# Issuing the narrow convolution products of a graph network in pairs on the two column halves of TensorE's array

## The chip, the cores and the metric

The kernel runs on one core of a Trainium2 chip. The metric is the device time of one execution in microseconds (us), from the first to the last instruction of the core and what lies around that span. Several executions were timed; the profile is of one further execution.

## The reference, cut to what matters

The reference is four graph layers over 3,125 nodes and 103,125 edges, each with a residual addition and a layer norm. The change lies in the fourth layer alone, a graph convolution network (GCN) of three layers of widths 16, 64 and 16:

```
deg = segment_sum(ones(E), col); dinv = rsqrt(deg)
norm = dinv[row] * dinv[col]
def gcn_layer(h, W, b):
    h = h @ W
    return segment_sum(norm[:, None] * h[row], col) + b
h = relu(gcn_layer(x, W1, b1))      # 16 -> 64
h = relu(gcn_layer(h, W2, b2))      # 64 -> 64
out = gcn_layer(h, W3, b3)          # 64 -> 16
```

## The kernel before, in words

The first three layers (five passes over the edges) take the span's first 3,870 us or so, and the change doesn't touch them. They also write, into DRAM, a table `adj` of 60 blocks: the edges are cut into chunks of 128 sorted by target, the target nodes into windows of D = 5, and a pair of chunk and window is an *item* (1,440 items, 24 to a block). For every item `adj` holds, for each source node and each of the 5 targets, the number of edges, in bf16.

Summing over edges is then a matrix product. Nodes lie as 125 partitions by Q = 25 slots. A convolution (`CONVS`, three of them, L1100) first splits its node values, in fp32, into three bf16 parts side by side in `xs` (DVE, `split_nodes`, L1727 and L1729): 3 x 16 = 48 columns in the two narrow convolutions (the first and the third), 3 x 64 = 192 in the wide one (the second). It then goes through 15 groups of 4 blocks:

- SP loads the group's 3,000 KB of `adj` into one of four buffers `wide` (L608). The load of group n waits until the products of group n - 4 are done (`g_made`), also across convolutions, so four groups are loaded ahead of each convolution.
- PE multiplies (L1108): 25 matmuls, one for each slot, with the slot's 125 x (up to 128) piece of `xs` as weights and 480 columns of `wide` as the moving data, added up in one bank of PSUM (`wide_a`). With 192 columns there are 25 more, with the remaining 64 columns as weights, into `wide_b`. `Conv.m` and `Conv.extra` are these column counts (48 and 0, or 128 and 64).
- DVE runs five scans (five more for `wide_b`) over the 96 items (L1743): a running sum that starts anew where the window changes (`item_same`), into `sums_a` and `sums_b`.
- PE *folds* the group before (`fold`, L1090 and L1094): four fp32 matmuls (eight in the wide convolution) that transpose the sums and add the three parts, by the constant matrices `fold1`, `fold3` and `ident`. The fold of group g stands behind the products of group g + 1 in PE's order, and waits for its scans (`g_scanned`) and for ACT to have copied out the fold two before (`g_flat`).
- ACT copies the fold to SBUF (L823, `folded`, two buffers) and stores it to DRAM (`runs`, L825), 30 KB a group in the narrow convolutions and 120 KB in the wide one. Before it overwrites a buffer it waits for the store from it, two groups back.

When all 15 stores have landed, POOL gathers each window's last item (L699), and DVE and PE go on with the small products of the layer (L851, L862). Ahead of the first convolution DVE makes `fold1`, `fold3` and `item_same` (L1770 to L1774), the scaled node values (L1775) and their split.

Of the kernel before, what the change touches and what calls it, by code (L numbers as in the profile page):

```python
# [30 lines left out]
P = 128  # L31
N = 3125
E = 103125
F = 16
# [3 lines left out]
H3 = 64  # L38
Q = 25
PN = N // Q  # L40
# [25 lines left out]
D = 5  # L66
# [11 lines left out]
GC = GB * BI  # L78
NA = 4


def build(nc, x_in, src_in, dst_in, chunks_in, typ_in, attr_in, w_type, w_gru0, w_net1, b_net1, w_net2, w_gru1, w_rel1,
# [3 lines left out]
    ALU = mybir.AluOpType  # L86
# [4 lines left out]
    with ctx:  # L91
        def sb(name, shape, dt=f32):
            return ctx.enter_context(nc.sbuf_tensor(name, shape, dt))
# [30 lines left out]
        ident = sb("ident", [P, P])  # L124
# [137 lines left out]
        wide = [sb(f"wide{k}", [P, GB, Q, BI * D], bf16) for k in range(NA)]  # L262
        item_same = sb("item_same", [P, NIT], bf16)
        item_ws = sb("item_ws", [P, 1 + NIT])
        xs = sb("xs", [PN, Q, 3 * H3], bf16)
        fold3 = sb("fold3", [P, H3])
        fold1 = sb("fold1", [3 * F, F])
        sums_a = [sb(f"sums_a{k}", [P, GC, D]) for k in range(2)]
        sums_b = [sb(f"sums_b{k}", [H3, GC, D]) for k in range(2)]
        folded = [sb(f"folded{k}", [GI, GB, H3]) for k in range(2)]  # L270


        ps = ctx.enter_context(nc.psum_tensor("ps", [P, 8 * 512], f32))
# [15 lines left out]
        fill_ps = ps[:, 3584:3584 + FILL * PN].rearrange("p (q i d) -> p q i d", q=Q, i=FILL)  # L289
        keyed_ps = ps[:, 3584:3584 + 2 * GI].rearrange("p (a n) -> p a n", a=2)  # L290
        wide_a = [ps[:, 512 * k:512 * k + GC * D].rearrange("p (i d) -> p i d", d=D) for k in range(2)]
        wide_b = [ps[0:H3, 512 * (2 + k):512 * (2 + k) + GC * D].rearrange("p (i d) -> p i d", d=D) for k in range(2)]
        fold_ps = [ps[0:GI, 512 * (4 + k):512 * (4 + k) + GB * H3].rearrange("p (b f) -> p b f", b=GB) for k in range(2)]

        def slots_ps(p, g):
# [69 lines left out]
        class Pass:  # L365

            def __init__(self, table, index, sums, width, kind, sizes, banks, before, typed_w=None):
                self.table, self.index, self.sums, self.width = table, index, sums, width
                self.kind, self.sizes, self.banks, self.typed_w = kind, sizes, banks, typed_w
                self.ng = groups = len(sizes)  # L370
                self.first = [sum(sizes[:g]) for g in range(groups)]
                self.cx = sum(sizes)
                self.cp = C - self.cx
                self.is_typed = typed_w is not None and groups > 0
                b = before
                self.number = b.number + 1 if b else 0

                self.builds = self.number >= 3
                self.buffers = len(banks)
                assert 2 * groups % self.buffers == 0 and self.cx <= CX  # L380
                self.by_type, self.by_type_t = (by_type, by_type_t) if self.number else (by_type0, by_type0_t)
                self.blocks = self.number * NB
                self.steps = self.number * NI
                self.split_no = (b.split_no if b else 0) + (1 if groups else 0)
                self.got_at = b.got_at + NI * b.cp * 16 if b else 0
                self.hot_at = b.hot_at + (16 * NI if b.number else 0) if b else 0
                self.code_at = self.number * 16 * NI
                self.pick_at = b.pick_at + NB * b.ng if b else 0
                self.type_at = b.type_at + (NB * b.ng if b.is_typed else 0) if b else 0
                self.net_at = b.net_at + (NB * NG if b.kind == "matvec" else 0) if b else 0  # L390
                self.attr_at = b.attr_at + (NI if b.kind == "matvec" else 0) if b else 0
# [10 lines left out]
        class Conv:  # L402

            def __init__(self, number, width, runs):
                self.number, self.width, self.runs = number, width, runs
                self.at = number * NGR
                self.m = min(3 * width, P)
                self.extra = 3 * width - self.m
                self.ends = ends_all[0:PN, 0:Q * width].rearrange("p (q f) -> p q f", f=width)

        CONVS = [Conv(0, F, runs16), Conv(1, H3, runs64), Conv(2, F, runs16)]
# [427 lines left out]
        def _(pe):  # L839
# [197 lines left out]
            for k in range(J // KT):  # L1037
                i = nc.tensor.transpose(keys_ps[:, k, :], src_p[:, k * KT:(k + 1) * KT], ident[:, :])
            for k in range(J // KT):
                i = nc.tensor.transpose(codes_ps[:, k, :], slot_of[:, k * KT:(k + 1) * KT], ident[:, :])  # L1040
            i.then_inc(k_out, 1)
            for n in range(2):
                pe.wait_ge(s_rows_in, n + 1)
                nc.tensor.matmul(misc_ps[:, 0:P], spread[:, :], ident[:, :], start=True,
                                 stop=True).then_inc(s_rows, 1)
# [6 lines left out]
                             stop=True).then_inc(s_rows, 1)  # L1052
# [3 lines left out]
                             stop=True).then_inc(i_prefix, 1)  # L1056
            for j in range(JW):
                pe.wait_ge(i_inside, j + 1)
                for k in range(NK):
                    m = nc.tensor.matmul(item_ps[:, k, :], inside[j % 2][0:PN, k * GI:(k + 1) * GI], window_wg[:, j, :],  # L1060
                                         start=(j == 0 and k == 0), stop=(j == JW - 1), skip_group_check=True)
                m.then_inc(i_counted, 1)
            product(L_gru[0])
            for k in (1, 2):
# [4 lines left out]
                if k == 2:  # L1069
# [3 lines left out]
                                     start=True, stop=True).then_inc(s_rows, 1)  # L1073
# [8 lines left out]
            def fold(c, g):  # L1082
                n = c.at + g
                w = c.width
                pe.wait_ge(g_scanned, n + 1)
                if n >= 2:
                    pe.wait_ge(g_flat, n - 1)
                for b in range(GB):
                    items = slice(b * BI, (b + 1) * BI)
                    m = nc.tensor.matmul(fold_ps[n % 2][:, b, 0:w],  # L1090
                                         sums_a[n % 2][0:c.m, items, :].rearrange("p i d -> p (i d)"),
                                         (fold3 if c.extra else fold1)[0:c.m, 0:w], start=True, stop=not c.extra)
                    if c.extra:
                        m = nc.tensor.matmul(fold_ps[n % 2][:, b, 0:w],  # L1094
                                             sums_b[n % 2][0:c.extra, items, :].rearrange("p i d -> p (i d)"),
                                             ident[0:c.extra, 0:w], start=False, stop=True)
                m.then_inc(g_folded, 1)

            def conv(c):
                pe.wait_ge(g_xs, c.number + 1)  # L1100
                for g in range(NGR):
                    n = c.at + g
                    pe.wait_ge(g_in[n % NA], 16 * (n // NA + 1))
                    if g >= 2:
                        pe.wait_ge(g_scanned, n - 1)
                    for out, m0, m in ((wide_a, 0, c.m), (wide_b, c.m, c.extra)):
                        for q in range(Q if m else 0):
                            i = nc.tensor.matmul(out[n % 2][0:m, :, :], xs[:, q, m0:m0 + m],  # L1108
                                                 wide[n % NA][0:PN, :, q, :], start=(q == 0), stop=(q == Q - 1))
                    i.then_inc(g_made, 1)  # L1110
                    if g:
                        fold(c, g - 1)
                fold(c, NGR - 1)

            conv(CONVS[0])
            product(L_gcn[0])
            conv(CONVS[1])
# [6 lines left out]
        def _(dve):  # L1124
            chain = {"n": 0, "t": None, "per": 0}

            def link(i):

                i.then_inc(s_dve, 1)
                chain["n"] += 1  # L1130
                v = chain["n"]
                if chain["t"] is not None:
                    v = chain["t"] * chain["per"] + (v - chain["per"])
                dve.wait_ge(s_dve, v)
# [25 lines left out]
            V = nc.vector  # L1160
# [572 lines left out]
            def conv(c):  # L1733
                for g in range(NGR):
                    n = c.at + g
                    dve.wait_ge(g_made, n + 1)
                    if g:
                        dve.wait_ge(g_scanned, n)
                    if n >= 2:
                        dve.wait_ge(g_folded, n - 1)  # L1740
                    for sums, made, m in ((sums_a, wide_a, c.m), (sums_b, wide_b, c.extra)):
                        for d in range(D if m else 0):
                            i = V.tensor_tensor_scan(  # L1743
                                sums[n % 2][0:m, :, d], item_same[0:m, g * GC:(g + 1) * GC], made[n % 2][0:m, :, d],
                                sums[1 - n % 2][0:m, GC - 1, d:d + 1] if g else 0.0, ALU.mult, ALU.add)
                    i.then_inc(g_scanned, 1)

            def of_chunk(c, k):
# [19 lines left out]

            dve.wait_ge(i_w_in, 16)
            V.memset(item_ws[:, 0:1], -1.0)  # L1770
            link(V.tensor_tensor(fold1[:, :], ident[0:3 * F, 0:F], ident[0:3 * F, F:2 * F], ALU.add))
            link(V.tensor_tensor(fold1[:, :], fold1[:, :], ident[0:3 * F, 2 * F:3 * F], ALU.add))
            link(V.tensor_tensor(fold3[:, :], ident[:, 0:H3], ident[:, H3:2 * H3], ALU.add))
            link(V.tensor_tensor(item_same[:, :], item_ws[:, 1:1 + NIT], item_ws[:, 0:NIT], ALU.is_equal))  # L1774
            link(V.tensor_tensor(y_, x_, per_node(dinv[:, :], F), ALU.mult))  # L1775
# [89 lines left out]
```

## Time and profile before

| | us |
|---|---|
| median of 3 runs (4425.74 to 4439.22) | 4437.59 |
| the profiled execution's own time | 4434.66 |
| its span, first to last instruction | 4432.9 |
| PE busy (76% of the span) | 3374.6 |
| DVE busy (66%) | 2940.5 |
| products of the convolutions, PE L1108, 1,500 matmuls | 329.1 |
| folds of the sums, DVE scans L1743 (`sums_a` alone, 210 of them) | 68.5 |

Times in rows are us from the span's start unless marked ns. A group of instructions is given by line, engine, operation and tile, then how often (x), the busy time and the mean ns of one. The chain of waits goes back from the last instruction, at each step to what released it. The granted clock (PEclk) is TensorE's, as a share of 2.4 GHz; 0.50 is 1.2 GHz. In shapes, 125\*128 125x480 means weights of 125 rows by 128 columns and a moving operand of 125 partitions by 480 columns.

### The profile page before, as it was taken

What the parts mean: (1) busy time and instruction counts of PE and PEld (TensorE: products, weight loads), DVE (VectorE), ACT (ScalarE), POOL (GpSimd) and SP (SyncE); (2) the same over time, 40 slices, a digit from 0 to 9 for tenths busy, and PEclk for the clock granted to TensorE, in tenths of its full rate; (3) what the DMA queues carried; (4) which work ended last, traced back from release to release, by engine and by line L of the source; (5) the groups of instructions that cost most, each with busy time, mean ns of one, the idle gap of its engine ahead of it and who ended that gap; (6) DMA issues with size and microseconds to landing.
All of it is one profiled execution on the core that took longest, in us unless ns stands there. A gap on an engine that the chain in (4) does not pass through costs nothing.

```text
span 4432.9 us, 92238 instructions
## 1 busy us (share of the span) xinstructions
PE 3374.6 (76%) x33723; PEld 2963.6 (67%) x33723; DVE 2940.5 (66%) x4359; ACT 703.5 (16%) x1305; POOL 2536.6 (57%) x2285
## 2 busy tenths in 40 slices
PE   5878877588888578888656777776777778486987
PEld 4777777577777467777545777775777777443554
DVE  5777777698989879899945666663566666332222
ACT  1222222000000000000012333331233333100000
POOL 3888887577777667777636555555655555500000
PEclk9888888599999789999858898886888988797978
DMA  2344343132333133333212222221222222484637
GB/s 82 113 116 118 107 122 102 30 76 75 76 76 76 27 76 78 75 76 76 51 35 62 77 85 79 81 77 33 80 77 77 84 78 75 157 333 175 231 138 299
DMA packets 223334, 438.90 MB, mean 99 GB/s; under 512 B 77434, under 2 KB 156990, under 8 KB 223240
## 3 DMA queue, kind: packets, MB, share of 16 engines
q1 hardware_dynamic: 127813, 413.58, 27.1%
q0 software_dynamic: 73152, 21.24, 5.3%
q10 hardware_dynamic: 22275, 2.77, 0.4%
q8 instruction: 66, 1.08, 0.1%
q14 instruction: 28, 0.23, 0.0%
HBM read 302.34 MB, written 134.90 MB: 99 GB/s over the span
## 4 chain that ended last, share of the span: by engine, by line
PE 37%; DVE 23%; issue 17%; POOL 13%; DMA 7%; DVEq 2%; SPq 1%; ACT 1%; POOLq 0%; ACTq 0%
PE ps L925 17%; POOL rows L658 9%; DVE tmp L1233 6%; PE ps L1108 5%; DVE msg L1258 3%; PE ps L980 3%; POOL ends L683 3%; DVE msg L1265 3%; DMA runs<-folded 3%; DVE hot_src L1568 2%; PE ps L940 2%; PE ps L919 2%; PE ps L970 2%; PE ps L862 2%; DMA rows<-table,slot 1%
## 5 line engine op out<-in xcount | busy, mean ns | idle before, releaser
L658 POOL DMA_INDIRECT rows<-tableR,slot x1156 | 1414.0, 1223 | 856.5 <-DVE slot L1193 375.8
L925 PE MATMUL ps<-x,hot_src 125*128 125x128 bf16 (+1 forms) x17748 | 1547.1, 245 | 0.0
L925 PEld LDWEIGHTS ps<-x,hot_src 125*128 125x128 fp8e4 x17748 | 1397.5, 107 | 6.2
L658 POOL DMA_INDIRECT rows<-table,slot x952 | 913.3, 959 | 378.0 <-issue 293.7
L1209 DVE TENSOR_REDUCE rows<-ps 128x32 f32<-128x288 f32 (+1 forms) x816 | 421.6, 517 | 688.3 <-PE ps L925 676.0
L996 PE MATMUL ps<-wn,attr 97*128 97x256 bf16 x4896 | 633.1, 282 | 177.3 <-DVE prod L1258 157.6
L919 PE MATMUL ps<-away,code 128*128 128x144 bf16 x1972 | 497.5, 252 | 229.4 <-DVE hot_src L1568 125.4
L996 PEld LDWEIGHTS ps<-wn,attr 97*128 97x128 bf16 x4896 | 476.2, 101 | 281.9 <-issue 212.0
L1233 DVE TENSOR_TENSOR tmp<-prod,flags 128x1536 bf16<-128x1536 bf16 x240 | 404.9, 1729 | 13.7 <-ACT flags L761 13.7
L919 PEld LDWEIGHTS ps<-away,code 128*128 128x128 fp8e4 x1972 | 222.5, 113 | 258.7 <-issue 245.7
L1108 PE MATMUL ps<-wide,xs 125*48 125x480 bf16 (+2 forms) x1500 | 329.1, 380 | 83.6 <-DVEq L1731 74.2
L755 ACT ACTIVATE flat<-run 128x384 f32<-128x384 f32 x170 | 145.5, 856 | 1498.8 <-DVE run L1355 1498.8
L940 PE MATMUL ps<-tmp 128*128 128x125 bf16 x1440 | 178.8, 264 | 256.3 <-DVE tmp L1233 256.3
L1258 DVE TENSOR_TENSOR msg<-ps,rows 128x1024 f32<-128x1024 f32 x272 | 330.7, 1216 | 2.8 <-PE ps L996 2.8
L1265 DVE TENSOR_REDUCE msg<-msg 128x64 f32<-128x1024 f32 x272 | 323.9, 1212 | 0.0
L699 POOL DMA_INDIRECT ends<-runs,window_end x15 | 17.9, 1192 | 530.2 <-DMA runs<-folded 526.6
L1108 PEld LDWEIGHTS ps<-wide,xs 125*48 125x48 bf16 (+2 forms) x1500 | 155.0, 106 | 242.1 <-DVEq L1731 75.6
L940 PEld LDWEIGHTS ps<-tmp 128*128 128x128 bf16 x1440 | 129.7, 127 | 272.9 <-issue 272.9
L980 PEld LDWEIGHTS ps<-ws,attr 128*128 128x128 f32 x1768 | 258.7, 213 | 12.8 <-issue 6.3
L980 PE MATMUL ps<-ws,attr 128*128 128x16 f32 x1768 | 254.6, 261 | 6.2 <-ACT attr L741 5.7
L1743 DVE TENSOR_TENSOR_SCAN sums_a<-item_same,sums_a,ps 48x96 f32<-48x96 bf16 (+1 forms) x210 | 68.5, 390 | 282.0 <-PE ps L1108 282.0
L741 ACT ACTIVATE attr<-ps 128x256 f32<-128x256 f32 (+1 forms) x408 | 164.0, 403 | 508.5 <-PE ps L970 505.5
(299 smaller groups left out, 3470.3 us busy)
## 6 DMA issues: line engine op xcount, KB each, us to landing
wide<-adj SPq DMA_DIRECT2D x45, 3000.0 KB, 16.3
hot_src<-hots SPq DMA_DIRECT2D x68, 624.0 KB
attr<-hiddens SPq DMA_DIRECT2D x68, 576.0 KB
sums<-flat SPq DMA_DIRECT2D x170, 192.0 KB, 1.9
hot_src<-hots SPq DMA_DIRECT2D x68, 480.0 KB
hots<-hot_src SPq DMA_DIRECT2D x34, 768.0 KB, 3.8
adj<-attr SPq DMA_DIRECT2D x30, 750.0 KB, 3.3
adj<-ends SPq DMA_DIRECT2D x30, 750.0 KB, 3.2
```

The source lines that it names most:

```text
L658: pool.indirect_dma_start(out=rows[h][:, c, 0:p.width], out_offset=None, in_=p.table[:, :], in_offset=bass.IndirectOffsetOnAxis(ap=slot[h] ...
L741: nc.scalar.activation(p.by_type_t[k][:, 0:m], turn_ps[k][:, 0:m], ACT.Copy).then_inc(e_left, 1)
L919: nc.tensor.matmul(o[:, c, :, :], code[h][:, at:at + P], away[:, :].unsqueeze(1).broadcast_to([P, F, S]), start=True, stop=False, skip_gro ...
L925: i = nc.tensor.matmul(o[:, c, :, q0:q0 + qn], hot_src[h][0:PN, at:at + P], x3[:, d, j, :, q0:q0 + qn], start=False, stop=(j == 2 and d == ...
L940: m = nc.tensor.matmul(fill_ps[:, :, i, :], hot_p[k][:, i0 + i, :], hot_d[k][:, i0 + i, :], start=True, stop=True)
L980: i = nc.tensor.matmul(typed_ps[h][:, k:k + F], p.by_type_t[n % 2][:, c * P:(c + 1) * P], ws[p.typed_w][:, :], start=True, stop=True)
L996: i = nc.tensor.matmul(edge_w[g % 2][:, c * F * F:(c + 1) * F * F], hid[h][:, at:at + P], wn23[:, d, :], start=(d == 0), stop=(d == 2), sk ...
L1108: i = nc.tensor.matmul(out[n % 2][0:m, :, :], xs[:, q, m0:m0 + m], wide[n % NA][0:PN, :, q, :], start=(q == 0), stop=(q == Q - 1))
L1209: V.tensor_reduce(rows[h][:, c0:c0 + m, 0:F], slots_ps(p, n), X, ALU.max).then_inc(e_picked, 1)
L1233: i = V.tensor_tensor(o, upto[:, 0:n].unsqueeze(1).broadcast_to([P, SUB, n]), item_keys[:, at, a, k * SUB:(k + 1) * SUB].rearrange("p b i ...
L1258: V.tensor_tensor(o, edge_w[g % 2].rearrange("p (c o i) -> p c o i", c=G, o=F), rows[h][:, g * G:(g + 1) * G, 0:F].unsqueeze(2).broadcast_ ...
L1265: sums_of[u] = mark(V.tensor_reduce(msg[h][:, 0:F, 1 + g * G:1 + (g + 1) * G].rearrange("p f j -> p j f"), prods[u % 3].rearrange("p (c o ...
```

## The change

Where a product's weights have 64 columns or fewer, the 25 slots now go by turns to the two halves of the array's columns: even slots write PSUM partitions 0 to 63, odd slots 64 to 127 (13 and 12 of them), each half adding up its own sum; the first matmul of each half starts its sum (`start=(q < 2)`), the last ends it. In the narrow convolutions these are all products, in the wide one those into `wide_b`. Narrow weights are read 64 columns wide instead of 48, so `xs` is cleared once (a new `memset` ahead of the first convolution). The scans then run on 128 partitions instead of 48 or 64, and the folds take 128 rows and add both halves: `fold1` becomes a 128 x 16 matrix, made by five operations instead of two, and `sums_b` is folded by `fold3` instead of `ident`. The built program gives the two halves tiles of 128 x 64 of the array at columns 0 and 64; before, the products with 48 or 64 columns had the same tile, always at column 0. The number of matmuls, scans, copies, loads and stores is the same.

```diff
-        fold1 = sb("fold1", [3 * F, F])
+        fold1 = sb("fold1", [P, F])
...
-        sums_b = [sb(f"sums_b{k}", [H3, GC, D]) for k in range(2)]
+        sums_b = [sb(f"sums_b{k}", [P, GC, D]) for k in range(2)]
...
-        wide_b = [ps[0:H3, 512 * (2 + k):512 * (2 + k) + GC * D].rearrange("p (i d) -> p i d", d=D) for k in range(2)]
+        wide_b = [ps[:, 512 * (2 + k):512 * (2 + k) + GC * D].rearrange("p (i d) -> p i d", d=D) for k in range(2)]
...
-                self.m = min(3 * width, P)
-                self.extra = 3 * width - self.m
+                self.wide = width == H3
...
-                    m = nc.tensor.matmul(fold_ps[n % 2][:, b, 0:w],
-                                         sums_a[n % 2][0:c.m, items, :].rearrange("p i d -> p (i d)"),
-                                         (fold3 if c.extra else fold1)[0:c.m, 0:w], start=True, stop=not c.extra)
-                    if c.extra:
+                    parts = ((sums_a, fold3), (sums_b, fold3)) if c.wide else ((sums_a, fold1),)
+                    for k, (sums, matrix) in enumerate(parts):
                         m = nc.tensor.matmul(fold_ps[n % 2][:, b, 0:w],
-                                             sums_b[n % 2][0:c.extra, items, :].rearrange("p i d -> p (i d)"),
-                                             ident[0:c.extra, 0:w], start=False, stop=True)
+                                             sums[n % 2][:, items, :].rearrange("p i d -> p (i d)"),
+                                             matrix[:, 0:w], start=(k == 0), stop=(k == len(parts) - 1))
...
-                    for out, m0, m in ((wide_a, 0, c.m), (wide_b, c.m, c.extra)):
-                        for q in range(Q if m else 0):
-                            i = nc.tensor.matmul(out[n % 2][0:m, :, :], xs[:, q, m0:m0 + m],
-                                                 wide[n % NA][0:PN, :, q, :], start=(q == 0), stop=(q == Q - 1))
+                    if c.wide:
+                        for q in range(Q):
+                            nc.tensor.matmul(wide_a[n % 2], xs[:, q, 0:P], wide[n % NA][0:PN, :, q, :],
+                                             start=(q == 0), stop=(q == Q - 1))
+                    out, m0 = (wide_b, P) if c.wide else (wide_a, 0)
+                    for q in range(Q):
+                        k = q % 2 * H3
+                        i = nc.tensor.matmul(out[n % 2][k:k + H3, :, :], xs[:, q, m0:m0 + H3], wide[n % NA][0:PN, :, q, :],
+                                             start=(q < 2), stop=(q >= Q - 2))
                     i.then_inc(g_made, 1)
...
-                    for sums, made, m in ((sums_a, wide_a, c.m), (sums_b, wide_b, c.extra)):
-                        for d in range(D if m else 0):
+                    for sums, made in ((sums_a, wide_a), (sums_b, wide_b))[0:1 + c.wide]:
+                        for d in range(D):
                             i = V.tensor_tensor_scan(
-                                sums[n % 2][0:m, :, d], item_same[0:m, g * GC:(g + 1) * GC], made[n % 2][0:m, :, d],
-                                sums[1 - n % 2][0:m, GC - 1, d:d + 1] if g else 0.0, ALU.mult, ALU.add)
+                                sums[n % 2][:, :, d], item_same[:, g * GC:(g + 1) * GC], made[n % 2][:, :, d],
+                                sums[1 - n % 2][:, GC - 1, d:d + 1] if g else 0.0, ALU.mult, ALU.add)
...
-            link(V.tensor_tensor(fold1[:, :], ident[0:3 * F, 0:F], ident[0:3 * F, F:2 * F], ALU.add))
-            link(V.tensor_tensor(fold1[:, :], fold1[:, :], ident[0:3 * F, 2 * F:3 * F], ALU.add))
+            link(V.memset(xs[:, :, :], 0.0))
+            link(V.tensor_tensor(fold1[:, :], ident[:, 0:F], ident[:, F:2 * F], ALU.add))
+            for at in (2 * F, H3, H3 + F, H3 + 2 * F):
+                link(V.tensor_tensor(fold1[:, :], fold1[:, :], ident[:, at:at + F], ALU.add))
```

DVE's order ahead of the first convolution, before (each `link` waits for the instruction to end):

```order
L1770 MEMSET item_ws 128x1
L1771 TENSOR_TENSOR fold<-ident 48x16
L1772 TENSOR_TENSOR fold<-fold,ident 48x16
L1773 TENSOR_TENSOR fold<-ident 128x64
L1774 TENSOR_TENSOR item_same<-item_ws 128x1440
L1775 TENSOR_TENSOR y<-x,dinv 125x400
```

And in the changed kernel, whose lines stand two to four further down:

```order
L1772 MEMSET item_ws 128x1
L1773 MEMSET xs 125x2400
L1774 TENSOR_TENSOR fold<-ident 128x16
L1776 TENSOR_TENSOR fold<-fold,ident 128x16 x4
L1777 TENSOR_TENSOR fold<-ident 128x64
L1778 TENSOR_TENSOR item_same<-item_ws 128x1440
L1779 TENSOR_TENSOR y<-x,dinv 125x400
```

The clearing of `xs`, which the built program does as 2,400 elements a partition, and three more additions now stand ahead of the node values' split. On PE nothing moves.

## Rows read from the trace of the kernel before

**Rows 1.** The page's chain that ended last, shares of the span by line.

```profile
PE ps L925 17%; POOL rows L658 9%; DVE tmp L1233 6%; PE ps L1108 5%; DVE msg L1258 3%; PE ps L980 3%; POOL ends L683 3%; DVE msg L1265 3%; DMA runs<-folded 3%; DVE hot_src L1568 2%; PE ps L940 2%; PE ps L919 2%; PE ps L970 2%; PE ps L862 2%; DMA rows<-table,slot 1%
```

**Rows 2.** The chain in order of time, wide convolution: start us, us, what.

```profile
4052.39 22.89 PE ps L1108 x100
...
4078.08 10.35 PE ps L1108 x50
...
4091.22 10.35 PE ps L1108 x50
...
4104.37 12.03 PE ps L1108 x50
```

**Rows 3.** Groups by line and shape, wide convolution (us 4052 to 4260).

```profile
L1108 PE MATMUL ps<-wide,xs 125*64 125x480 bf16 x375 | 78.8, 367 | 0.0
L1108 PEld LDWEIGHTS ps<-wide,xs 125*64 125x64 bf16 x375 | 40.0, 110 | 37.9 <-issue 6.0
L1108 PEld LDWEIGHTS ps<-wide,xs 125*128 125x128 bf16 x375 | 37.8, 104 | 57.4 <-DVEq L1731 13.6 <-issue 11.5
...
L1743 DVE TENSOR_TENSOR_SCAN sums_a<-item_same,sums_a,ps 128x96 f32<-128x96 bf16 x70 | 22.9, 395 | 144.5 <-PE ps L1108 144.5
L1743 DVE TENSOR_TENSOR_SCAN sums_b<-item_same,sums_b,ps 64x96 f32<-64x96 bf16 x70 | 22.4, 381 | 0.0
```

**Rows 4.** Stretches: us, busy time (instructions) of PE, PEld, DVE, ACT, POOL, PEclk, DMA share, GB/s.

```profile
3702.60:3707.00 4.40, 4.38 (x32) 4.40 (x33) 1.48 (x3) 0.97 (x2) 3.28 (x4) 0.50 0.42 130
3945.00:3965.00 20.00, 17.45 (x96) 9.70 (x94) 4.89 (x15) 0.67 (x3) 0.00 (x0) 1.00 1.03 414
4309.90:4312.50 2.60, 2.56 (x7) 1.13 (x8) 0.00 (x0) 0.00 (x0) 0.00 (x0) 0.50 0.00 0
```

**Rows 5.** The chain in order of time, first narrow convolution.

```profile
3891.38 12.71 PE ps L1108 x50
3904.09 0.95 PE ps L1090 x8
3905.32 12.81 DMA runs<-folded
3918.47 14.50 DMA runs<-folded
...
4007.99 7.28 DMA runs<-folded
```

**Rows 6.** The chain in order of time, second narrow convolution.

```profile
4309.94 11.66 PE ps L1108 x50
...
4352.19 20.37 DMA wide<-adj
...
4402.47 5.26 PE ps L1108 x25
4407.75 1.64 DVE sums_a L1743 x5
4409.43 1.02 PE ps L1090 x8
4410.72 1.70 DMA runs<-folded
```

**Rows 7.** Memsets of DVE, by line and shape.

```profile
L1648 DVE MEMSET norm<- 128x816 f32 x1 | 0.7, 738 | 0.2 <-DVE wn L1646 0.2
```

**Rows 8.** DVE's timeline ahead of the first convolution: start us, us, engine, what.

```profile
3885.70 0.16 DVE L1771 TENSOR_TENSOR fold<-ident 48x16 f32<-48x16 f32 x1
...
3885.89 0.17 DVE L1772 TENSOR_TENSOR fold<-fold,ident 48x16 f32<-48x16 f32 x1
```

**Rows 9.** PE's timeline: start us, us, engine, what, [idle before <-releaser].

```profile
3702.62 0.66 PE L940 MATMUL ps<-tmp 128*128 128x125 bf16 x4 [3.45 <-DVE tmp L1233]
...
3962.65 5.24 PE L1108 MATMUL ps<-wide,xs 125*48 125x480 bf16 x25 [1.28 <-DMA wide<-adj]
...
4309.94 11.66 PE L1108 MATMUL ps<-wide,xs 125*48 125x480 bf16 x50 [3.58 <-DVEq L1731]
```

## The prediction

> **What bounds the kernel now.** I read the page's chain of waits first. The products that the change touches, PE L1108, hold 5% of the span and the stores `runs<-folded` 3% [rows 1]; all else in that chain stays as it is. So I read the three convolutions one by one, in the chain in order of time.
>
> The wide one is bound by PE. The 50 products of a group take 10.35 us, and from one group to the next it is 4091.22 - 4078.08 = 13.14 us, with no wait in between [rows 2]. So a product takes 10.35 / 50 = 0.207 us, whether its weights fill 128 columns or 64, and the eight fold matmuls take 13.14 - 10.35 = 2.79 us. Four of the 15 groups are 1.68 us longer (12.03) [rows 2].
>
> The two narrow ones are bound by the DMA queues, except at their ends. In the first, the chain leaves PE after two groups and one fold and follows the stores to the end. Each row there is one store, on which the store two groups on waits (two buffers); from 3918.47 to 4007.99 the chain makes six such steps, so 12 groups, 7.46 us each [rows 5]. Meanwhile the loads run at 414 GB/s with the queues full [rows 4]: 3,000 KB (3.07 MB) take 7.4 us. PE needs only 25 x 0.207 + 0.94 = 6.1 us a group and waits, 1.28 us in the row shown [rows 9]. In the second, the chain is PE at the start, the loads in the middle, and at the end the last group's products (5.26 us), its scans, its fold and a last store [rows 6].
>
> **The change part by part.** All durations are of the profiled execution, so the sum starts from its 4434.66 us; the median of the three runs is 2.9 us above that, which I leave aside.
>
> *Clearing `xs` and building `fold1`.* Both stand on DVE right ahead of the first split, and PE waits for that; no other work covers them. 816 elements cleared took 738 ns, 0.904 ns each [rows 7]. The built program clears 2,400 elements: 2.2 us. The upper bound is all 4,800 bf16 values at that rate, 4.3 us; I take 2.2, as elements are what the row prices. The three more additions start 0.19 us apart [rows 8]: 0.6 us. Together **+2.7 us**.
>
> *A pair of products.* No row shows two matmuls on different columns at once. From below, a pair costs what one product costs, 0.207 us (each streams 480 columns); from above, two products one after the other, 0.414 us, or more if the weight loads come out of cover. I take 0.207: a weight load of 64 columns (110 ns) already hides behind a running product, as does one of 128 columns (104 ns) [rows 3], and two of them, 0.22 us, are about as long as one product. The 25 slots then make 13 turns, 12 pairs and a single: 13 x 0.207 = 2.69 us instead of 5.17.
>
> *Wide convolution.* Each group loses 12 x 0.207 = 2.48 us and then takes 5.17 + 2.69 + 2.79 = 10.65 us. What could be late next is not: a load takes 7.4 us, the ten scans about 10 x 0.39 = 3.9 us (a scan of 128 partitions takes 395 ns, of 64 partitions 381 [rows 3]), and a fold's scans have the next group's 7.9 us of products to end in. 15 groups: **-37.2 us**. The four longer groups I leave as they are; two more or fewer would be 3.4 us.
>
> *First narrow convolution.* What counts is when the first store goes. Until then PE does two groups' products, 12.71 us, of which 12.71 - 50 x 0.207 = 2.36 us comes from the clock being low at first [rows 5]. With pairs it is 26 x 0.207 + 2.36 = 7.74 us: **-5.0 us**. The stores and loads then keep their 7.46 us a group, only sooner. Faster products buy nothing more here.
>
> *Second narrow convolution.* The loads start when the first group is made. It took 25 x 0.207 plus a low clock's 11.66 - 50 x 0.207 = 1.31 us, 6.48 us; with pairs 2.69 + 1.31 = 4.0: **-2.5 us**. The eleven loads behind it keep their pace. At the end the last group's 5.26 us of products lie on the chain [rows 6]. At full clock they become 2.69: -2.5. But PE will now idle about 7.45 - 2.69 - 0.94 = 3.8 us between groups. After 3.45 us without work the clock stood at 0.50, its 1.2 GHz level, after 3.58 us too, whereas with pauses of 1.28 us it stood at 1.00, 2.4 GHz [rows 4, 9]. At half clock the 13 turns take 5.38 us and the folds twice as long: about +0.5. I take the middle: **-1.0 us**. In the middle of both narrow convolutions that clock costs nothing, since 5.38 + 1.9 us still fit into 7.45.
>
> *The rest.* Scans on 128 partitions instead of 48, and folds on 128 rows instead of 48 or 64, cost nothing: the rows of the wide convolution have both sizes side by side, at 395 and 381 ns [rows 3], and eight folds in 2.79 us. All stores and loads are unchanged.
>
> Sum: 2.7 - 37.2 - 5.0 - 2.5 - 1.0 = -43.0 us, and 4434.66 - 43.0 = **4392 us**. This case's own range is 4380 to 4404: clearing up to 2.1 more, the tail 1.5 either way, the longer groups 3.4 either way, pairs at 0.225 us another 3.4, and the runs' own spread.
>
> **The rivals.** *The halves run one after the other* (0.414 us a pair), as no row excludes. Then PE gains nothing anywhere and DVE's preparation is left: 4434.66 + 2.7 = 4437 us. For it speaks that nothing in the trace has run on two parts of the array at once; against it that loading and streaming already go on together.
>
> *Half of the weight loads come out of cover*, so that a pair takes 0.207 + 0.110 = 0.317 us. A group's 25 slots take 12 x 0.317 + 0.207 = 4.01 us instead of 5.17. The wide convolution gains 15 x 1.16 = 17.4, the first narrow one 2.3, the second 1.2 + 0.5: less the 2.7, that is -18.7, 4416 us. Against it: today's loads leave no gap at all at 0.207 us. The Trainium skill, page "TensorE: Matmul & The Clock Gate", Part 3, "Measured speedup vs the span model", has three column tiles 2.38 times as fast as one after the other; an estimate from that, 2 x 2.38 / 3 = 1.59 times for two, puts a pair at 0.26 us and the sum at about 4404 us. No row here bears on it.
>
> *All weight loads of the half-width products come out of cover*, and the kernel gets slower: a load would wait for the product running on the other half, so each product takes 0.207 + 0.110 = 0.317 us. The wide convolution loses 15 x 25 x 0.110 = 41 us. A narrow group would take 25 x 0.317 + 0.94 = 8.9 us, above the queues' 7.45, so that PE sets the pace: some 137 us of 15 groups with start and end, against 4007.99 - 3891.38 = 117 in the first [rows 5] and 4410.72 - 4309.94 = 101 in the second [rows 6], +20 and +36. With the 2.7 that is +100, 4535 us. It costs more than a measurement can miss from the point at which over 0.028 of the 0.110 us shows: (13.3 - 2.7) / 375 products. Against it stand rows 3: at full width and at half, loads into the same 125 rows are hidden under the product before. A rule of the Trainium skill is this rival: "TensorE: Matmul & The Clock Gate", Part 3, "The mechanism", says that a weight load overlaps running matmuls only where its group of rows differs, and the two halves share all rows. By that rule today's group of 50 would already take 50 x 0.31 = 15.6 us; the trace has 10.35, so the trace disagrees for one tile, and for two no row decides.
>
> **How the numbers follow.** About 0.3% (13.3 us) can be told from no change. Pairs together: 0.74. Half the loads out of cover: 0.09, mostly a gain of over 0.3%. One after the other: 0.11, no change. All loads out of cover: 0.06, slower. So faster 0.81, same 0.12, slower 0.07. The range has to hold the first two cases, 0.83: 4380 to 4418.
>
> **What would show it.** Right: in the wide convolution, from one group to the next about 10.7 us, with 50 products in about 7.9; in the first narrow one, the first store some 2.3 us sooner and the same 7.46 us between stores; PE idle for about 3.8 us between narrow groups, partly at clock 0.50; a memset of about 2.2 us ahead of the split. Wrong: 50 wide products still in 10.35 us (one after the other), in about 9.2 (half the loads), or in more than 10.35 (all loads); or a wait for loads, scans or stores between the wide groups, which would mean that another engine has become the bound.

## The result and the profile after

The changed kernel took 4368.55 us (median of 4 runs, 4362.85 to 4373.36) against 4435.76 before (median of 4): a ratio of 0.9852, 95% interval 0.9831 to 0.9872. The direction was forecast and its main mechanism, the pairs, is there, but the time lies 11 us under the range that was to hold it (4380 to 4418, most likely 4392). The profiled execution took 4368.53 us, its span 4366.4.

Where the time went, read from the two chains of waits and DVE's timelines:

| stretch | before | after | difference | predicted |
|---|---|---|---|---|
| start to the preparation (DVE's memset of `item_ws`) | 3885.7 | 3877.3 | -8.5 | 0 |
| preparation to the first product | 5.7 | 8.9 | +3.3 | +2.7 |
| first product to the wide convolution's first | 161.0 | 158.3 | -2.7 | -5.0 |
| that to the second narrow convolution's first product | 257.6 | 199.9 | -57.7 | -37.2 |
| that to the end | 123.0 | 122.1 | -0.9 | -3.5 |

The wide convolution, in the chain of the changed kernel (start us, us, what), in place of [rows 2]:

```profile
4054.27 5.17 PE ps L1105 x25
4059.44 2.75 PE ps L1110 x25
4062.19 1.82 PE ps L1091 x16
4064.01 5.07 PE ps L1105 x25
4069.07 2.75 PE ps L1110 x25
4071.82 1.82 PE ps L1091 x16
4073.65 5.07 PE ps L1105 x25
```

L1105 are the 25 products of full width, L1110 the 25 of half width, now in pairs, L1091 the eight folds (each fp32 matmul is two records). A group takes 4073.65 - 4064.01 = 9.64 us instead of 13.14. The pairs are what was predicted: 2.75 us, for 2.69 by the sum. But the folds fell too, from 2.79 to 1.82 us, which the prediction had left as they were; and from the third group on none is longer than the rest, where four had been by 1.68 us.

The same kernel's groups by line and shape, wide convolution, in place of [rows 3]:

```profile
L1105 PE MATMUL ps<-wide,xs 125*128 125x480 bf16 x375 | 80.3, 372 | 13.4 <-DVEq L1733 13.4
L1110 PE MATMUL ps<-wide,xs 125*64 125x480 bf16 x375 | 42.3, 368 | 0.0
...
L1091 PE MATMUL ps<-fold,sums_a 128*120 128x64 f32 x120 | 23.6, 279 | 1.4 <-DVE sums_b L1745 1.4
L1091 PE MATMUL ps<-fold,sums_b 128*120 128x64 f32 x120 | 22.9, 273 | 0.0
L1745 DVE TENSOR_TENSOR_SCAN sums_a<-item_same,sums_a,ps 128x96 f32<-128x96 bf16 x70 | 22.9, 395 | 89.5 <-PE ps L1110 89.5
L1745 DVE TENSOR_TENSOR_SCAN sums_b<-item_same,sums_b,ps 128x96 f32<-128x96 bf16 x70 | 22.5, 390 | 0.0
...
L1110 PEld LDWEIGHTS ps<-wide,xs 125*64 125x64 bf16 x375 | 20.8, 110 | 20.7 <-issue 6.0
```

One half-width product still takes 368 ns from its start to its end and one of its weight loads 110, as before; the engine's busy time fell from 78.8 to 42.3 us and that of the loads from 40.0 to 20.8, because both now run two at a time. Scans on 128 partitions take 390 ns where 64 took 381, as foreseen.

The chain ahead of and through the first narrow convolution, in place of [rows 5]:

```profile
3877.32 0.45 issue
3877.77 2.07 DVE xs L1773
...
3886.19 7.89 PE ps L1110 x44
3894.09 0.96 PE ps L1091 x8
3895.32 12.72 DMA runs<-folded
3908.37 14.54 DMA runs<-folded
...
3997.94 9.73 DMA runs<-folded
```

The clearing took 2.07 us, priced at 2.2, and DVE stood 0.45 us before it. The first store goes 9.13 us after the first product, not 13.94: 4.8 us sooner, as predicted. But the last store, seven steps on, takes 9.73 us where it took 7.28 [rows 5], and half of the gain is gone. The loads of the convolution run out shortly before that store ends; stretches (us, then busy time of PE, PEld, DVE, ACT, POOL, PEclk, DMA share, GB/s) of the kernel before, then of the changed one:

```profile
4010.00:4015.00 5.00, 0.00 (x0) 0.00 (x0) 0.00 (x0) 0.00 (x0) 0.00 (x0) 0.50 0.69 254
```

```profile
4000.00:4005.00 5.00, 0.00 (x0) 0.00 (x0) 0.00 (x0) 0.00 (x0) 0.00 (x0) 0.50 1.01 408
4005.00:4008.00 3.00, 0.00 (x0) 0.00 (x0) 0.00 (x0) 0.00 (x0) 0.05 (x1) 0.50 0.30 95
```

At the full rate of about 417 GB/s, 254 GB/s over 5 us is 3.0 us of transfer and 95 over 3 us is 0.7: by this estimate the transfers end at about 4013.0 and 4005.7, 121.7 and 119.5 us after the first product, some 2.2 us sooner.

The second narrow convolution, in place of [rows 6]:

```profile
4244.32 8.03 PE ps L1110 x50
...
4256.07 19.76 DMA wide<-adj
...
4335.77 5.42 PE ps L1110 x25
4341.22 1.64 DVE sums_a L1745 x5
4342.91 1.02 PE ps L1091 x8
4344.21 1.71 DMA runs<-folded
```

And more stretches of the changed kernel, with the same columns:

```profile
3905.00:3910.00 5.00, 1.10 (x9) 0.91 (x8) 1.64 (x5) 0.22 (x1) 0.00 (x0) 0.82 1.03 413
3910.00:3915.00 5.00, 4.78 (x24) 2.13 (x25) 0.00 (x0) 0.00 (x0) 0.00 (x0) 0.50 1.04 419
4064.00:4190.00 126.00, 125.28 (x859) 70.94 (x856) 41.84 (x134) 5.38 (x14) 0.00 (x0) 1.00 0.90 332
4335.80:4341.00 5.20, 5.20 (x25) 2.11 (x25) 0.00 (x0) 0.22 (x1) 0.00 (x0) 0.50 0.06 6
```

In the first narrow convolution PE now idles between groups, once 4.12 us on end, and the products behind that pause run at clock 0.50, as was foreseen; there it costs nothing, as the stores keep their (3997.94 - 3908.37) / 12 = 7.46 us a group. The last group's products of the second one lie at clock 0.50 too and take 5.42 us, no less than the 5.26 of before. In the wide convolution the clock stands at 1.00 from the third group on, up to 4190 us.

### The profile page after: what moved, and what is told of

Its sections match the earlier page's. It is cut to its first block, busy times and chain, and to the rows that moved or that the text cites. A ratio compares the mean times of both kernels' runs of the same rounds, so it can differ in the third digit from the quotient of the medians.

```text
span 4366.4 us, 92242 instructions
## 1 busy us (share of the span) xinstructions
PE 3272.7 (75%) x33723; PEld 2912.7 (67%) x33723; DVE 2942.6 (67%) x4363; ACT 704.4 (16%) x1305; POOL 2535.9 (58%) x2285
## 4 chain that ended last, share of the span: by engine, by line
PE 34%; DVE 21%; issue 17%; POOL 17%; DMA 7%; DVEq 2%; SPq 1%; ACT 1%; POOLq 0%; ACTq 0%
PE ps L924 17%; POOL rows L657 14%; DVE tmp L1235 7%; PE ps L979 3%; POOL ends L682 3%; DMA runs<-folded 3%; DVE hot_src L1570 2%; PE ps L939 2%; DVE msg L1260 2%; PE ps L918 2%; DVE msg L1267 2%; PE ps L969 2%; PE ps L1105 2%; PE ps L861 2%; PE ps L1110 2%
## 5 line engine op out<-in xcount | busy, mean ns | idle before, releaser
L995 PE MATMUL ps<-wn,attr 97*128 97x256 bf16 x4896 | 622.3, 279 | 177.0 <-DVE prod L1260 156.5
L1110 PE MATMUL ps<-wide,xs 125*64 125x480 bf16 x1125 | 167.1, 454 | 109.2 <-DVEq L1733 64.9
L682 POOL DMA_INDIRECT ends<-sums,end_i x125 | 166.0, 1328 | 109.3 <-issue 62.5
L1260 DVE TENSOR_TENSOR prod<-ps,rows 128x1024 f32<-128x1024 f32 x136 | 166.0, 1220 | 86.7 <-DMA rows<-table,slot 82.8
```

Of the source, the lines that this page charges most:

```text
L682: pool.indirect_dma_start(out=ends[:, q, 0:p.width], out_offset=None, in_=p.sums[:, :], in_offset=bass.IndirectOffsetOnAxis(ap=end_i[:, q: ...
L995: i = nc.tensor.matmul(edge_w[g % 2][:, c * F * F:(c + 1) * F * F], hid[h][:, at:at + P], wn23[:, d, :], start=(d == 0), stop=(d == 2), sk ...
L1110: i = nc.tensor.matmul(out[n % 2][k:k + H3, :, :], xs[:, q, m0:m0 + H3], wide[n % NA][0:PN, :, q, :], start=(q < 2), stop=(q >= Q - 2))
L1260: V.tensor_tensor(o, edge_w[g % 2].rearrange("p (c o i) -> p c o i", c=G, o=F), rows[h][:, g * G:(g + 1) * G, 0:F].unsqueeze(2).broadcast_ ...
```

## The experiments

The theory after the result: the folds got faster because all their weights now have 128 rows, while before weights of 128 rows (`sums_a`) and of 64 (`sums_b`) alternated, and each change of shape cost time; and the four longer groups, whose products began at a low clock (0.57 in the first of them, below), came from those slow folds. The rival: the pairs of products did both. A second question was the part ahead of the change, 8.5 us shorter in identical code. The start of the first longer group of the kernel before:

```profile
4104.00:4108.00 4.00, 4.00 (x13) 1.67 (x13) 0.76 (x3) 0.38 (x1) 0.00 (x0) 0.57 1.00 398
```

**Folds on 128 rows, products unpaired.** An edit of the kernel before; the upper 64 rows of `sums_b` hold zeros.

```diff
-        sums_b = [sb(f"sums_b{k}", [H3, GC, D]) for k in range(2)]
+        sums_b = [sb(f"sums_b{k}", [P, GC, D]) for k in range(2)]
...
-                                             sums_b[n % 2][0:c.extra, items, :].rearrange("p i d -> p (i d)"),
-                                             ident[0:c.extra, 0:w], start=False, stop=True)
+                                             sums_b[n % 2][:, items, :].rearrange("p i d -> p (i d)"),
+                                             ident[:, 0:w], start=False, stop=True)
...
+            for k in range(2):
+                link(V.memset(sums_b[k][H3:P, :, :], 0.0))
```

> The kernel before, with its products unpaired, but the sums of wide_b kept and folded on 128 rows (the upper 64 cleared once, about 1 us on DVE ahead of the first convolution), so that all eight folds of a wide group have weights of 128 rows. Theory (the folds lost time because weights of 128 and of 64 rows alternate): eight folds in about 1.7 us instead of 2.79, a wide group in about 12.0 instead of 13.14, 17 us in all. Theory of the clock (the four groups that are 1.68 us longer, the clock low right behind a fold, come from those slow folds): no longer groups, 7 us more, so about 23 us faster than before less the 1 us. Rival (pairs of products are what shortened the folds and ended the longer groups, by whatever way): folds in 2.79 us and four longer groups as before, time the same.

4412.89 us (6 runs) against 4427.89 before (15 runs): ratio 0.9974 (0.9957 to 0.9991). Its chain in the wide convolution (L1108 the products, L1090 the folds of `sums_a`, L1094 those of `sums_b`):

```profile
4094.70 10.24 PE ps L1108 x50
4104.94 0.35 PE ps L1090 x2
4105.30 0.21 PE ps L1094 x2
4105.51 0.21 PE ps L1090 x2
```

The first fold matmul after the products takes 0.35 us, the seven others 0.21 each: 1.83 us, with no pair of products anywhere. All 13 groups that follow the second one take 10.24 us of products; none is longer. From the first product of the wide convolution to its last scan it was 182.8 us instead of 203.7, 20.9 us less. The whole execution gained less than the 22 us expected: the interval allows 4 to 19. What took the rest, these runs don't show. The rival, which wanted folds in 2.79 us and four longer groups, falls by the chain.

**Pairs, but half of the folds on 64 rows again.** An edit of the changed kernel; it leaves the odd slots' part of `wide_b` out of the sums.

```diff
-                                             sums[n % 2][:, items, :].rearrange("p i d -> p (i d)"),
-                                             matrix[:, 0:w], start=(k == 0), stop=(k == len(parts) - 1))
+                                             sums[n % 2][0:P - k * H3, items, :].rearrange("p i d -> p (i d)"),
+                                             matrix[0:P - k * H3, 0:w], start=(k == 0), stop=(k == len(parts) - 1))
```

> The changed kernel, with the paired products, but the sums of wide_b folded from their lower 64 rows alone, so that weights of 128 and 64 rows alternate in the folds again (this leaves the odd slots' part out of the last 64 columns of the wide convolution). Theory (alternation): eight folds in about 2.8 us instead of 1.68, wide groups in 10.75 instead of 9.64, 17 us slower than the changed kernel, with the clock's longer groups possibly back (about 1.7 us each). That would be the 4392 us or so that was predicted, 43 us under the kernel before. Rival (the pairs shortened the folds): folds stay at 1.68 us, time that of the changed kernel.

4396.88 us (4 runs), ratio 0.9927 (0.9911 to 0.9944) to the same runs of before. Its chain:

```profile
4071.47 2.75 PE ps L1110 x25
4074.22 2.84 PE ps L1091 x16
4077.06 6.76 PE ps L1105 x25
4083.82 2.75 PE ps L1110 x25
4086.57 2.80 PE ps L1091 x16
4089.37 5.17 PE ps L1105 x25
```

And its clock in the long products and behind them:

```profile
4077.10:4080.50 3.40, 3.40 (x10) 1.31 (x10) 0.32 (x2) 0.38 (x1) 0.00 (x0) 0.53 1.00 420
4080.50:4100.00 19.50, 19.50 (x124) 11.04 (x122) 5.83 (x19) 0.38 (x1) 0.00 (x0) 1.00 0.70 253
```

The folds are back at 2.80 us, and four groups again have full-width products of 6.8 us instead of 5.17, in the group shown at 0.53 of the full clock right behind a fold. In the profiles this kernel took 505.7 us from the preparation to the end, the one before 547.2: 41.5 us less, where the prediction, which had the folds just so, said 43.0. By its runs it gained less, 25 to 39 us.

**The folds of before in another order.** The kernel before, with a group's four folds of `sums_a` (128 rows) first and its four of `sums_b` (64 rows) behind them.

```diff
-                    if c.extra:
+                for b in range(GB if c.extra else 0):
...
```

> The kernel before with the same eight folds of a wide group in another order: the four of sums_a (128 rows), then the four of sums_b (64 rows), so that the shape of the weights changes twice a group instead of eight times. Theory (each change of shape costs about 0.14 us): eight folds in about 8 x 0.21 + 2 x 0.14 = 2.0 us instead of 2.79, 12 us faster than before, and 7 more if the longer groups go. Rival (weights of 64 rows are slow by themselves, or the sums on 64 partitions are): 2.79 us as before, no change of time.

4411.26 us (10 runs), ratio 0.9962 (0.9948 to 0.9977). Its chain (L1110 is all 50 products here, L1090 the folds of `sums_a`, L1096 those of `sums_b`):

```profile
4068.27 10.35 PE ps L1110 x50
4078.62 0.98 PE ps L1090 x8
4079.60 0.98 PE ps L1096 x8
4080.58 10.35 PE ps L1110 x50
```

Four folds on 128 rows take 0.98 us, and so do four on 64: the rows themselves cost nothing. With two changes of shape in the folds instead of eight they take 1.96 us instead of 2.79, 0.14 for each change that is gone. And no group is longer here either. The Trainium skill, page "TensorEngine Tiling (Array Packing)", "Key Properties", says that a change of the tiling mode, not of the tile alone, drains TensorE; for changes between weights of 128 and of 64 rows the trace agrees, at 0.14 us a time.

**The even half first, then the odd one.** The changed kernel, all 13 even slots ahead of the 12 odd ones.

```diff
-                    for q in range(Q):
+                    for q in (*range(0, Q, 2), *range(1, Q, 2)):
```

> The changed kernel with the half-width products in another order: all 13 even slots (lower half of the columns), then all 12 odd ones (upper half), so that neighbours lie on the same half. Theory (a pair runs together because its two products lie on different halves): the 25 products take 5.17 us again instead of 2.75, a wide group 12.06 instead of 9.64, so 36 us slower in the wide convolution and about 5 in the narrow ones, some 41 us over the changed kernel. Rival (products at half width got cheaper for another reason, or the halves overlap over longer distances): 2.75 us stays, time that of the changed kernel.

4405.76 us (4 runs), ratio 0.9956 (0.9939 to 0.9973). The chain, and stretches of the products of L1110 alone (us, busy time of PE and PEld, PEclk, DMA share, GB/s; a record that crosses an edge counts on both sides):

```profile
4075.62 5.07 PE ps L1105 x25
4080.69 4.40 PE ps L1110 x25
4085.09 1.82 PE ps L1091 x16
```

```profile
4080.60:4082.46 1.86, 1.84 (x9) 1.02 (x10) 1.00 1.01 409
4082.46:4083.08 0.62, 0.62 (x8) 0.42 (x7) 1.00 1.04 423
4083.08:4084.90 1.82, 1.82 (x12) 0.88 (x8) 1.00 0.25 67
```

Neither expectation holds: 4.40 us, between 2.75 and 5.17. Nine products in 1.86 us are one after the other; then eight come in 0.62 us, two at a time, and the rest go singly again. So the first four odd products ran beside the last four even ones, which also fits the sum, as four products of about 0.2 us are the 0.77 us that 4.40 lies under 5.17: the first odd one started while three even ones that stand ahead of it had not. The gain does come from running on both halves at once, but the two need not be neighbours.

**Blocks of four.** As the changed kernel, with q running over 0, 2, 4, 6, 1, 3, 5, 7, 8, 10 and so on.

> The changed kernel with four even slots, then four odd ones, and so on, instead of one by one. In the run with all even slots first, the first four odd products ran beside the last four even ones, and 25 products took 4.40 us. Theory (TensorE starts a product on an idle half while up to about three older ones still wait for the other): nearly all run in pairs, 25 products in 2.8 to 3.2 us. Rival (only direct neighbours pair up, one pair at each change of half): 25 products in about 4 us, and each wide group 1.2 us longer than in the changed kernel.

One run, 4374.70 us. Its chain:

```profile
4100.64 5.06 PE ps L1105 x25
4105.70 2.75 PE ps L1110 x25
4108.45 1.82 PE ps L1091 x16
```

2.75 us, as with pairs of neighbours: TensorE finds its pairs across blocks of four, where three older products of the busy half stand between a product and its partner. One run's chain is enough for this reading, though one run's time is not for a comparison of times.

**The changed kernel again, and two variants of it.** The first is the same file; the second has pairs and 128-row folds in the wide convolution alone; the third clears only what no split writes:

```diff
-            link(V.memset(xs[:, :, :], 0.0))
+            link(V.memset(xs[:, :, 3 * F:H3], 0.0))
```

> The changed kernel once more. From the clearing ahead of the first convolution (its memset of one column) to the end the first profile took 489 us against 547 before, 58 us; the other 8 us of the 67 lie ahead of the change, in code that is the same in both. Theory (chance: the part ahead of the change ended between 3876 and 3891 us in six profiles): 489 us again within 5, the start of that stretch anywhere from 3875 to 3892, and medians about 58 us apart. Rival (the change moves the part ahead of it): that part ends near 3877 again, and the medians are 67 us apart.

> The changed kernel with pairs and 128-row folds in the wide convolution alone; the narrow convolutions, fold1 and the missing clearing as before. Theory (the wide convolution carries the gain; in the narrow ones the queues set the pace, and what the start saves, about 5 us in the first and 1 to 4 in the second, is mostly paid for by the 3.3 us of preparation and a low clock): about 491 to 494 us from the preparation to the end, so 2 to 5 us over the changed kernel. Rival (the narrow convolutions carry a third of the gain, as their share of the products says): some 20 us over the changed kernel.

> The changed kernel, clearing only the 16 columns of each slot that no split writes (25 x 16 values a partition instead of 4,800). Theory (the clearing lies on the path, and its price goes by its elements): 0.2 to 0.4 us instead of 2.07, the first product 1.7 us sooner after the preparation began (7.2 instead of 8.9 us) and the end as much sooner; too little for the timing to tell. Rival (hidden, or strided clearing is as slow): 8.9 us as in the changed kernel.

| kernel | median us (runs) | ratio to before, 95% | start of the preparation | preparation to end |
|---|---|---|---|---|
| before | 4425.49 (9) | | 3885.7 | 547.2 |
| changed, again | 4372.71 (4) | 0.9874 (0.9856 to 0.9893) | 3882.8 | 490.3 |
| wide alone | 4368.01 (5) | 0.9875 (0.9854 to 0.9895) | 3873.4 | 491.7 |
| small clearing | 4371.54 (4) | 0.9879 (0.9860 to 0.9897) | 3881.3 | 484.9 |

(The last two columns are of the profiled executions; those of the kernel before are of its first one.) The part ahead of the change ended anywhere from 3873.4 to 3890.8 in the ten profiles, though its code is the same in all of them: the 8.5 us of the first comparison lie within that spread, and here the medians lie 53 us apart, not 67. The wide convolution carries the whole gain that the runs can tell: without any pairs in the narrow ones the time is the same. What the narrow ones gain by pairs, 2.7 and 0.9 us in the first profile, is about what the preparation costs. The small clearing takes 0.23 us instead of 2.07, and the first product comes 6.63 us after the preparation began instead of 8.92, 2.3 us sooner, more than was expected since the pause of 0.45 us ahead of it went too. None of the three can be told from another by its runs, so no version is shown to beat the changed kernel.

## Why the prediction was right and wrong

*What bounds each convolution* was right: PE in the wide one, the DMA queues in the narrow ones.

*A pair of products*: 0.207 us was taken, between 0.207 and 0.414. 25 products took 2.75 us for 2.69. That case had 0.74, and the runs settle it: with the order alone changed, 25 products cost 1.65 us more. The three rivals are out, as they wanted 5.17, 4.01 and more than 5.17 us; so is the estimate of 0.26 us a pair, which makes 3.3 us. The rule by which weight loads overlap running matmuls only in another group of rows (the Trainium skill, "TensorE: Matmul & The Clock Gate", Part 3, "The mechanism") does not hold here for the two halves, which share all rows: PEld's busy time fell to 20.8 us for 375 loads of 110 ns each, under running products. Nor is the start of matmuls in strict order, as the same section has it: the run with the even half first shows otherwise.

*The folds* are the step that failed: "folds on 128 rows instead of 48 or 64, cost nothing", with eight folds kept at 2.79 us. The cost of each fold was read as that of its work, 0.35 us a matmul, when 0.14 of it was the change of shape from the fold before it. The edit that swapped 64 rows for 128 took that away: 0.97 us a group, some 14 us over the convolution. The rows before held a hint: the four folds of a narrow group, all on 48 rows and with fewer moving columns, take 0.95 us [rows 5], 0.24 each. (The row "folds of the sums" in the table of the time before is DVE's scans, 68.5 us, and no price of a fold.)

*The longer groups* were left "as they are", with 3.4 us either way. They went, all four, 6.7 us: they occur with slow folds (in the kernel before and in the pairs with half folds, four each) and not without (none in the eight other profiles), whether the products are paired or not. That the slow folds bring the low clock is shown by these runs; by what property of them is not.

These two make about 21 us. With the pairs' 15 x 2.42 = 36.3 us that is 57 of the 57.7 us that the wide convolution gained, where 37.2 were predicted.

*The first narrow convolution* gained 2.7 us, not 5.0. The step that was off: what counts there is not the first store alone. A store takes 14.5 us beside the loads and 1.71 us behind the last of them [rows 5; the chain of the second narrow convolution], and the last store ends some 2 us after the loads do; those start with the first group made. The first group's scans began 5.30 us after the first product instead of 7.69, 2.4 us sooner, for 12 turns of 0.2 us; the loads ended some 2.2 us sooner, and that is what remained. The last store's 9.73 us for 7.28 fit that, though no run here changed the loads alone.

*The second narrow convolution*: -0.9 us, predicted -3.5. The head lost to a longer low clock at its start (8.03 us for the first 50 products, 6.7 by the sum), the tail to the low clock at its end (5.42 us). The last fold, priced at twice its time in that case, took 1.02 us as before. In the five profiles with pairs throughout, these last products took 5.42 us twice, 4.18 once and 2.83 twice (once in the run with half folds): the middle that was taken is about their mean, and what decides between them is not shown.

*The preparation* cost 3.3 us for 2.7, 0.45 of it the pause ahead of the clearing.

The prediction's sum for a kernel with all its own assumptions, slow folds included, was 43.0 us; that kernel was run, and its profile gained 41.5 from the preparation on. In part that is luck: its last products happened to fall at full clock, and its runs gained 25 to 39 us. The first profile of the changed kernel gained 58 us from the preparation on: to the 41.5 come about 21 us of folds and clock, less some 4 us by which the narrow convolutions were slower in it than in that run. The other 8.5 of the 66.5 us between the two spans lie in code that was not touched.

## What to carry to other kernels

Products with 64 columns of weights or fewer, put on the two halves of the columns by turns, take the time of half as many, if PE is the bound where they stand; where queues set the pace, they gain only what the first group comes sooner. Before costing an fp32 or other small matmul by its row, look at what shape its neighbour has: a run of matmuls that alternate between weights of 128 and of 64 rows pays at each change, and putting equal shapes together, or padding to equal shapes, gave it back here with as many matmuls as before (0.14 us for each change). And when two executions differ ahead of the change, look at more profiles before giving the change the credit.

## What was not expected of the hardware

A change between weights of 128 rows and of 64 costs 0.14 us, beside matmuls that take 0.21 us each behind one of their own shape. TensorE started products of an idle half ahead of three older ones of the busy half; in blocks of four, 25 products took the same 2.75 us as in strict alternation. And in the wide convolution, where PE was busy for 116.00 of the 116 us from 4064 to 4180 in all ten profiles, the clock fell to about half behind some folds in the two kernels whose folds took 2.8 us, and in none of the eight profiles where they took 1.8 to 2.0.
